# Layer 3 of the last chunk but one: steady tile split against drain tile split in a three-layer product network

## The chip, the cores and the metric

The kernel runs on one core of a Trainium2 chip. The metric is device time in microseconds (us) of one execution; lower is better. All engines of the core are used: TensorE (PE in the profile, with its weight loads as PEld), VectorE (DVE), ScalarE (ACT), GpSimd (POOL) and SyncE's DMA queue (SP).

## The reference

A batch of 512 samples, each with 32 fields of 16 dimensions, goes through three layers. Every layer multiplies all pairs (row h of x, row m of x0) and mixes the products with a weight:

```
z = einsum('bhd,bmd->bhmd', x, x0).reshape(B, h * 32, D)
xk = relu(einsum('oc,bcd->bod', W, z) + b)
x, xk = (xk[:, :half], xk[:, half:])   # layers 1 and 2; layer 3 keeps all of xk as a result
```

The results of the three layers are summed over the 16 dimensions, concatenated (256 values per sample) and multiplied by `Wo`, plus `bo`: one number per sample. W1 is 128 x 1024, W2 and W3 are 128 x 2048, all in float32.

## The kernel before, in words

**Chunks and iterations.** The 512 x 16 columns are cut into 16 chunks of 512 columns (`NCHUNK` = 16, chunks 0 to 15). Iteration i works on layer 1 of chunk i, layer 2 of chunk i-1 and layer 3 of chunk i-2. So iteration 16 has layer 2 of chunk 15 and layer 3 of chunk 14, iteration 17 has layer 3 of chunk 15 alone, and an iteration 18 exists for ScalarE's and VectorE's left-over steps only. Iterations 4 to 13 are a hardware loop, all others are written out.

**Groups.** The contraction of a layer is cut into tiles of 128 rows, and four tiles make a group. Layer 1 has one group (position 0), layer 2 has four (positions 1 to 4), layer 3 has four (positions 5 to 8). A group is called by iteration and position below: 16.6 is the second group of layer 3 of chunk 14, 17.5 the first group of layer 3 of chunk 15.

**What one group costs.** TensorE can multiply a tile as plain float32 ("native", L955), or as a "split" tile: the product z is rounded to a high part (`zh`), the rest is the low part (`zl`), the weight has a high and a low part too, and three matmuls in the reduced type take the place of one in float32: high by high (L961), high by low (L965), low by high (L984). The work of a group passes from engine to engine:

- VectorE makes z from one factor `a_ps` in PSUM and four columns blocks of `b_fac` (L703, called from `product` at L773). Where `by_dve` is 1, the fourth tile's product goes to a PSUM bank, `zx_ps` (L783).
- ScalarE rounds the split tiles of z to `zh` (L552) and, where `by_dve` is 1, copies `zx_ps` to its high part (L558). It also copies the next factors into `a_ps` (L468) and takes the layers' outputs out of PSUM (L506, L517), in an order written out by hand.
- GpSimd makes `zl` = z - zh for the two or three tiles in z (L650). VectorE makes the low part of the tile in `zx_ps` (L800, `subtract`), one group later than the product: it is issued behind the next product.
- TensorE does the native tile (L955), the high parts (L961, L965; L969 for VectorE's tile), then the low parts (L984; L988 for VectorE's tile). The split copy of VectorE's tile at positions 6 and 8 is kept in two buffers of its own, `zh_fourth` and `zl_fourth`.

Three slots of z, zh and zl are used in turn (`RING` = 3): the product of a group waits until GpSimd is done with the group three before.

**Which tiles are split.** The tables are `SPLIT` (split tiles per group), `BY_DVE` (whether VectorE has one of them) and, for layer 3 while the pipeline drains, `DRAIN_SPLIT` and `DRAIN_BY_DVE`:

```
SPLIT = {1: (2,), 2: (3, 3, 3, 3), 3: (3, 4, 3, 4)}
BY_DVE = {1: (1,), 2: (1, 0, 1, 0), 3: (1, 1, 1, 1)}
DRAIN_SPLIT, DRAIN_BY_DVE = (3, 3, 3, 3), (1, 0, 1, 0)
```

In layer 3 of the steady state each group has VectorE's tile, positions 5 and 7 have one native tile and positions 6 and 8 none. In a drain all four positions have one native tile and positions 6 and 8 have no tile of VectorE's. GpSimd has 2, 3, 2, 3 tiles in either case.

**Order at the end.** VectorE's `body(i)` (L814) goes through the positions: product, then the subtract left over from the position before. What is left over from the last position of an iteration (`left_over`, L807) is issued at position 0 of the next. In iteration 17 nothing else is done at position 0; then come `pool12(16)` at position 3 (L676: sum over the dimensions of layer 2's last results) and the product of 17.5. Behind the last group VectorE runs `early_samples` (L678: L683 on 128 x 480 and two of L688 on 64 x 480, the weighted sums of all samples but the last 32), then `pool3(15)` (L696) and the last addition (L859). ScalarE copies the factor for 17.5 and 17.6 at position 3 of iteration 17 (`a_to_psum(3, 0, 15)`), behind its work for 16.8. TensorE's L998 waits for `early_samples`, its last L984 of 17.8 for GpSimd's `zl`.

Which groups take the drain tables is decided by `drains`; `by_dve_of` and `parts_of` read it, and every engine's program calls these.

Of the kernel before, what the change touches and what calls it, by code (L numbers as in the profile page):

```python
# [50 lines left out]
NCHUNK = N // CH  # L51
# [144 lines left out]

def drains(i, layer):

    return layer == 3 and isinstance(i, int) and i >= NCHUNK


def by_dve_of(i, layer, g):

    if i_is(i, 1) and layer == 2:
        return FIRST_BY_DVE[g]
    return DRAIN_BY_DVE[g] if drains(i, layer) else BY_DVE[layer][g]


def parts_of(i, layer, g):

    by_dve = by_dve_of(i, layer, g)
    split = DRAIN_SPLIT[g] if drains(i, layer) else SPLIT[layer][g]
    return GT - split, GT + QUARTER[layer] - by_dve, by_dve
# [840 lines left out]
```

## Time and profile before

| what | us |
|---|---|
| median of 3 runs (446.81 to 446.89) | 446.81 |
| the profiled execution, its own time | 446.51 |
| its span on the core | 444.7 |

The profiled execution is one run. Its span is the time from the first to the last recorded instruction; 1.8 us of its own time lie around that. The chip granted TensorE full clock through the whole span (a mean of 1.0). A timeline row gives the start, the duration, engine, line, operation, the tiles written and read with their shape, the number of merged instructions, and in brackets the idle time before it with what ended it. Neighbouring instructions of VectorE and ScalarE overlap by about 0.1 us in the records (the next begins while the last one's end is still being written), so the pitch from start to start is a little less than the duration.

### The profile page before, as it was taken

How to read it: one execution, taken by the hardware profiler on the slowest of the kernel's cores; microseconds unless marked ns; L12 is line 12 of the kernel's file. 1: busy time of each engine (PE TensorE's matmuls, PEld its weight loads, DVE VectorE, ACT ScalarE, POOL GpSimd, SP SyncE). 2: the span in 40 equal slices, each digit the busy share in tenths (PEclk: the TensorE clock that was granted, in tenths of full speed). 3: DMA queues.
4: the chain of work that ended last, by engine and by line, in shares of the span. 5: the costliest groups of instructions: out<-in, count | busy, mean ns of one | idle time of the engine just before them, and what ended most of it. 6: DMA issues, size and time to landing. Idle time of an engine off the chain costs nothing.

```text
span 444.7 us, 6101 instructions
## 1 busy us (share of the span) xinstructions
PE 439.1 (99%) x1640; PEld 306.4 (69%) x1640; DVE 418.0 (94%) x406; ACT 327.3 (74%) x427; POOL 406.3 (91%) x149
## 2 busy tenths in 40 slices
PE   8999999999999999999999999999999999999998
PEld 4545667767777776777767776776777777677674
DVE  3679989999999999999999999999999999989997
ACT  1467689869687786968779596886968778685762
POOL 0375899999999999999999999999999999999995
PEclk9999999999999999999999999999999999999999
DMA  8868859447658283774817457382755724331100
GB/s 318 284 231 276 303 162 311 137 172 197 205 143 247 46 238 127 174 227 110 256 49 222 165 165 236 73 238 90 198 203 152 243 49 118 124 61 35 31 18 2
DMA packets 17585, 73.77 MB, mean 166 GB/s; under 512 B 2083, under 2 KB 2211, under 8 KB 13220
## 3 DMA queue, kind: packets, MB, share of 16 engines
q1 hardware_dynamic: 17284, 72.96, 55.1%
q10 hardware_dynamic: 288, 0.66, 0.5%
q8 instruction: 6, 0.10, 0.1%
q14 instruction: 7, 0.06, 0.0%
HBM read 57.35 MB, written 0.00 MB: 129 GB/s over the span
## 4 chain that ended last, share of the span: by engine, by line
PE 84%; DVE 3%; DMA 3%; POOL 3%; issue 3%; ACT 2%; SPq 1%; DVEq 0%; POOLq 0%; ACTq 0%
PE y_ps L955 16%; PE y_ps L984 15%; PE y_ps L961 15%; PE y_ps L965 15%; PE y_ps L969 8%; PE y_ps L977 6%; PE y_ps L988 5%; POOL zl L650 3%; DMA w_raw<-w_dram 2%; PE y_ps L931 2%; DMA shifted<-x_dram 1%; DVE z L703 1%; DVE a_rep L688 1%; ACT zh L552 1%; PE y_ps L880 0%
## 5 line engine op out<-in xcount | busy, mean ns | idle before, releaser
L650 POOL TENSOR_TENSOR zl<-z,zh 128x1536 fp32r<-128x1536 f32 (+1 forms) x139 | 397.8, 2901 | 17.8 <-ACT zh L552 17.0
L703 DVE TENSOR_TENSOR z<-a_ps,b_fac 128x1536 f32<-128x1536 f32 (+3 forms) x134 | 244.0, 1826 | 12.7 <-PE y_ps L977 7.3
L552 ACT ACTIVATE zh<-z 128x1536 fp32r<-128x1536 f32 (+1 forms) x139 | 173.3, 1246 | 90.7 <-DVE z L703 90.2
L961 PE MATMUL y_ps<-zh,w_high 128*128 128x512 f32 x339 | 171.9, 507 | 0.0
L965 PE MATMUL y_ps<-zh,w_low 128*128 128x512 f32 x339 | 132.8, 392 | 0.0
L984 PE MATMUL y_ps<-zl,w_high 128*128 128x512 f32 x339 | 106.9, 411 | 0.6 <-POOL zl L650 0.6
L955 PE MATMUL y_ps<-z,w_raw 128*128 128x512 f32 x194 | 98.9, 591 | 0.0
L961 PEld LDWEIGHTS y_ps<-zh,w_high 128*128 128x128 f32 x339 | 63.7, 188 | 33.7 <-issue 19.2
L965 PEld LDWEIGHTS y_ps<-zh,w_low 128*128 128x128 f32 x339 | 63.8, 188 | 33.2 <-issue 23.3
L984 PEld LDWEIGHTS y_ps<-zl,w_high 128*128 128x128 f32 x339 | 63.2, 188 | 21.9 <-issue 7.2
L703 DVE TENSOR_TENSOR zx_ps<-a_ps,b_fac 128x512 f32<-128x512 f32 x90 | 61.8, 687 | 0.0
L800 DVE TENSOR_TENSOR zl<-zx_ps,zh 128x512 fp32r<-128x512 f32 x63 | 42.7, 678 | 0.0
L955 PEld LDWEIGHTS y_ps<-z,w_raw 128*128 128x128 f32 x194 | 36.4, 188 | 9.0 <-issue 1.0
L468 ACT ACTIVATE a_ps<-a_rep 128x512 f32<-128x512 f32 x62 | 36.7, 591 | 1.2 <-DMA a_rep<-x_sb 1.2
L558 ACT ACTIVATE zh<-zx_ps 128x512 fp32r<-128x512 f32 x63 | 36.8, 584 | 0.4
L517 ACT ACTIVATE results<-y_ps,cols_sb 64x512 f32<-64x512 f32 (+2 forms) x48 | 32.2, 674 | 6.2 <-PE y_ps L984 5.4
L703 DVE TENSOR_TENSOR z<-x_ps,shifted 128x1024 f32<-128x1024 f32 x30 | 35.1, 1211 | 1.6 <-PE y_ps L955 1.4
L977 PE MATMUL y_ps<-z,w_sum 128*128 128x512 f32 x60 | 28.3, 594 | 0.0
L988 PE MATMUL y_ps<-zl,w_high 128*128 128x512 f32 x63 | 24.8, 394 | 0.0
L969 PE MATMUL y_ps<-zh,w_low 128*128 128x512 f32 x63 | 24.7, 392 | 0.0
L969 PE MATMUL y_ps<-zh,w_high 128*128 128x512 f32 x63 | 24.5, 389 | 0.0
L506 ACT ACTIVATE x_sb<-y_ps,cols_sb 64x512 f32<-64x512 f32 x31 | 21.0, 676 | 4.3 <-PE y_ps L988 3.9
(63 smaller groups left out, 270.8 us busy)
## 6 DMA issues: line engine op xcount, KB each, us to landing
b_fac<-xb_dram SPq DMA_DIRECT2D x13, 2048.0 KB, 10.4
a_rep<-x_sb SPq DMA_DIRECT2D x62, 256.0 KB, 4.0
shifted<-xt_dram SPq DMA_DIRECT2D x15, 1024.0 KB, 6.8
b_fac<-xb_dram SPq DMA_DIRECT2D x6, 1024.0 KB, 9.9
shifted<-xt_dram SPq DMA_DIRECT2D x15, 256.0 KB, 7.9
shifted<-x_dram SPq DMA_DIRECT2D x2, 512.0 KB, 6.0
w_raw<-w_dram SPq DMA_DIRECT2D x1, 640.0 KB, 8.4
w_raw<-w_dram SPq DMA_DIRECT2D x1, 576.0 KB, 8.6
```

The lines of the kernel that those rows point to most:

```text
L552: nc.scalar.activation(zh[:, slot, 0:end - native, :], z[:, slot, native:end, :], ACT.Copy).then_inc(zh_ready, 1)
L558: nc.scalar.activation(dve_part("high", pos, slot, end - native), zx_ps[:, ZX_BANK[pos], :], ACT.Copy).then_inc(zxh_ready, 1)
L650: nc.gpsimd.tensor_tensor(zl[:, slot, 0:end - native, :], z[:, slot, native:end, :], zh[:, slot, 0:end - native, :].bitcast(F32), ALU.subtract
L703: return nc.vector.tensor_tensor(dst, factor.unsqueeze(1).to_broadcast(list(dst.shape)), others, ALU.mult)
L800: nc.vector.tensor_tensor(low, zx_ps[:, ZX_BANK[pos], :], high.bitcast(F32), ALU.subtract).then_inc(zxl_ready, 1)
L955: mm = nc.tensor.matmul(y, w_raw[layer][:, (natives + splits).index((g, t)), :], z[:, slot, t, :], start=(g == 0 and t == 0), stop=False)
L961: mm = nc.tensor.matmul(y, wh[layer][:, w, :], zh[:, slot, t, :], start=(g == 0 and t == 0 and not front), stop=False)
L965: mm = nc.tensor.matmul(y, wl[layer][:, w, :], zh[:, slot, t, :], start=False, stop=False)
L969: mm = nc.tensor.matmul(y, weights[layer][:, x_weights, :], dve_part("high", pos, slot, x_part), start=False, stop=False)
L977: mm = nc.tensor.matmul(y, w_raw[layer][:, (natives + splits).index((g, t)), :], z[:, slot, t, :], start=False, stop=False)
L984: mm = nc.tensor.matmul(y, wh[layer][:, w, :], zl[:, slot, t, :], start=False, stop=end_here)
L988: mm = nc.tensor.matmul(y, weights, dve_part("low", pos, slot, x_part), start=False, stop=last)
```

## The change

One comparison in `drains` is changed, so that layer 3 of iteration 16 (chunk 14) no longer takes the drain tables, while iteration 17 (chunk 15) still does:

```
 def drains(i, layer):
 
-    return layer == 3 and isinstance(i, int) and i >= NCHUNK
+    return layer == 3 and isinstance(i, int) and i > NCHUNK
```

Groups 16.5 and 16.7 are the same by either table. Groups 16.6 and 16.8 change: from one native tile and three tiles split by ScalarE and GpSimd, to no native tile, three tiles split by ScalarE and GpSimd, and a fourth split by VectorE.

## Rows read from the trace of the kernel before

**Rows 1.** The page: span, then busy time, share of the span and instructions of each engine.

```profile
span 444.7 us, 6101 instructions
PE 439.1 (99%) x1640; PEld 306.4 (69%) x1640; DVE 418.0 (94%) x406; ACT 327.3 (74%) x427; POOL 406.3 (91%) x149
```

**Rows 2.** Stretch 430 to 435: length, busy time by engine, PE clock, DMA share, GB/s.

```profile
430.00:435.00 5.00, 5.00 (x21) 3.72 (x20) 5.00 (x6) 2.96 (x5) 5.00 (x3) 1.00 0.00 0
```

**Rows 3.** Timeline of GpSimd: groups 16.2, 17.5, 17.6, 17.7 and 17.8.

```profile
407.27 3.52 POOL L650 TENSOR_TENSOR zl<-z,zh 128x1536 fp32r<-128x1536 f32 x1 [0.83 <-ACT zh L552]
...
428.20 2.42 POOL L650 TENSOR_TENSOR zl<-z,zh 128x1024 fp32r<-128x1024 f32 x1
430.55 3.53 POOL L650 TENSOR_TENSOR zl<-z,zh 128x1536 fp32r<-128x1536 f32 x1
434.00 2.44 POOL L650 TENSOR_TENSOR zl<-z,zh 128x1024 fp32r<-128x1024 f32 x1
436.36 3.70 POOL L650 TENSOR_TENSOR zl<-z,zh 128x1536 fp32r<-128x1536 f32 x1
```

**Rows 4.** Timeline of VectorE: product of 16.7 to product of 17.5.

```profile
417.43 1.74 DVE L703 TENSOR_TENSOR z<-a_ps,b_fac 128x1536 f32<-128x1536 f32 x1
419.10 0.69 DVE L703 TENSOR_TENSOR zx_ps<-a_ps,b_fac 128x512 f32<-128x512 f32 x1
419.69 2.28 DVE L703 TENSOR_TENSOR z<-a_ps,b_fac 128x2048 f32<-128x2048 f32 x1
421.89 0.68 DVE L800 TENSOR_TENSOR zl<-zx_ps,zh 128x512 fp32r<-128x512 f32 x1
422.49 0.67 DVE L665 TENSOR_REDUCE pooled<-results 64x32 f32<-64x512 f32 x1
424.01 1.76 DVE L703 TENSOR_TENSOR z<-a_ps,b_fac 128x1536 f32<-128x1536 f32 x1 [0.86 <-ACT a_ps L468]
```

**Rows 5.** Timeline of VectorE: the sums behind the last group.

```profile
434.73 1.98 DVE L683 TENSOR_SCALAR a_rep<-pooled,cols_sb 128x480 f32<-128x480 f32 x1
436.81 3.76 DVE L688 SCALAR_TENSOR_TENSOR a_rep<-pooled,cols_sb,a_rep 64x480 f32<-64x480 f32 x1
440.61 0.71 DVE L688 SCALAR_TENSOR_TENSOR a_rep<-pooled,cols_sb,a_rep 64x480 f32<-64x480 f32 x1
```

**Rows 6.** Timeline of ScalarE: rounding of 16.2, 16.8 (with the copy behind it) and 17.6.

```profile
405.64 1.49 ACT L552 ACTIVATE zh<-z 128x1536 fp32r<-128x1536 f32 x1 [1.25 <-DVE z L703]
...
422.00 1.49 ACT L552 ACTIVATE zh<-z 128x1536 fp32r<-128x1536 f32 x1 [0.73 <-DVE z L703]
423.40 0.58 ACT L468 ACTIVATE a_ps<-a_rep 128x512 f32<-128x512 f32 x1
...
428.60 1.49 ACT L552 ACTIVATE zh<-z 128x1536 fp32r<-128x1536 f32 x1 [0.76 <-DVE z L703]
```

**Rows 7.** Timeline of TensorE: start of groups 15.8, 16.1, 16.8, 17.5; the last low parts.

```profile
396.89 0.39 PE L961 MATMUL y_ps<-zh,w_high 128*128 128x512 f32 x1
...
399.66 1.02 PE L955 MATMUL y_ps<-z,w_raw 128*128 128x512 f32 x2
...
426.30 1.02 PE L955 MATMUL y_ps<-z,w_raw 128*128 128x512 f32 x2
...
428.55 0.85 PE L984 MATMUL y_ps<-zl,w_high 128*128 128x512 f32 x3
429.23 1.02 PE L955 MATMUL y_ps<-z,w_raw 128*128 128x512 f32 x2
...
440.25 0.86 PE L984 MATMUL y_ps<-zl,w_high 128*128 128x512 f32 x3
```

**Rows 8.** Timeline, all engines: the turn from iteration 15 to iteration 16.

```profile
398.41 1.48 ACT L552 ACTIVATE zh<-z 128x1536 fp32r<-128x1536 f32 x1
...
399.79 0.57 ACT L558 ACTIVATE zh_fourth<-zx_ps 128x512 fp32r<-128x512 f32 x1
...
400.46 0.69 DVE L800 TENSOR_TENSOR zl_fourth<-zx_ps,zh_fourth 128x512 fp32r<-128x512 f32 x1 [1.39 <-ACT zh_fourth L558]
```

## The prediction

> **What bounds the kernel now.** The page comes first: over the whole span TensorE is busy 99% of the time, VectorE 94%, GpSimd 91% [rows 1]. That says that TensorE sets the pace on average; it does not say who sets it in the last 30 us, where the change is. So the second view is the busy time by stretch: in a stretch of the drain, PE, DVE and POOL are all busy for 5.00 of 5.00 us [rows 2]. Three engines are within a few hundredths of each other, and only the rows of each can say who waits for whom. The timeline of GpSimd shows a pitch of 2.35 us for a group with two tiles (428.20 to 430.55) and of 3.45 us for one with three (430.55 to 434.00) [rows 3]: 5.80 for a pair. TensorE takes 2.93 us per group (426.30 to 429.23), 5.86 for a pair [rows 7]. It reaches the low parts of 16.8 at 428.55, some 0.3 after GpSimd had finished them and gone on to 17.5 (428.20) [rows 3, 7], and those of 17.8 at 440.25, 0.19 after GpSimd's end at 436.36 + 3.70 = 440.06 [rows 3, 7]. So GpSimd and TensorE run abreast, GpSimd a fifth of a microsecond ahead.
>
> The end itself hangs on GpSimd. VectorE's three sums behind the last group are the rows to look at: the same L688 on the same 64 x 480 shape takes 3.76 us the first time and 0.71 the second [rows 5]. The first ends at 440.57, which is 0.51 after GpSimd's last subtraction (440.06); the second runs with GpSimd idle. L683 likewise lasts 1.98 us and ends at 436.71, 0.35 after GpSimd went from 17.7 to 17.8 at 436.36 [rows 3, 5]. I read this as VectorE being held off by a GpSimd instruction that is under way, for operations that read and write SBUF only. Then the chain is: rounding of 17.6, GpSimd's 17.6, 17.7 and 17.8 back to back, L688 twice, the two last matmuls, the output. The Trainium skill's page "SBUF — State Buffer", section "Who interferes with whom", says that a VectorE instruction with two SBUF inputs, or one in a 2-port mode, and a GpSimd instruction that reads SBUF exclude each other, the later one blocking in full; the 3.76 against 0.71 us agree.
>
> **The change, part by part.** Groups 16.6 and 16.8 change, two of each of the following.
>
> *TensorE.* A native tile goes and a split tile comes. A group of four split tiles has 12 matmuls and took 2.77 us (396.89 to 399.66); a group with one native tile 2.93 [rows 7]. That is 0.16 us less, 0.32 for both. None of it reaches the end: in 16.8 TensorE now gets to the low parts after 8 matmuls of 2.77 / 12 = 0.23, at 426.30 + 1.84 = 428.14, and GpSimd's result is there only at about 428.2. TensorE waits, then has four low parts in place of three (0.92 us) and ends at about 429.2 to 429.3, where it ended before (429.23). 16.6 goes the same way. Taken as 0. Both ends for the range: 0 and -0.32.
>
> *GpSimd.* Three tiles per group, as before, only at another place in the slot. 0.
>
> *ScalarE.* The rounding keeps its size; a copy of `zx_ps` to its high part is added in each group (0.57 us; it starts 0.10 before the rounding ends) [rows 8]. In 16.6 it lies in time in which ScalarE would wait for VectorE's next product anyway; those waits are 0.7 us and more where a row shows one [rows 6]. In 16.8 it is on the path: VectorE waits for it.
>
> *VectorE.* By pitch the product of four tiles costs 2.20 us (419.69 to 421.89). It becomes a product of three (1.67, 417.43 to 419.10), the one into `zx_ps` (0.59, to 419.69) and a subtract (0.60, 421.89 to 422.49) [rows 4]: 2.86, so 0.66 more per group. The subtract of 16.6 is issued behind the product of 16.7; the subtract of 16.8 comes at position 0 of iteration 17, with no product ahead of it, and stands ahead of `pool12(16)` and the product of 17.5. The same spot one iteration earlier shows what that costs: VectorE stood idle for 1.39 us until ScalarE had the high part [rows 8].
>
> **No DMA is added or moved**, and no queue of SyncE waits for these groups: all inputs are in SBUF by then. The spread of layer 2's last output, which feeds the copy at 423.40, is issued from an activation that follows the rounding of 16.6 and keeps its place.
>
> **The sum.** I follow the clock of the profiled execution.
>
> 1. The product of 16.7 started at 417.43 behind 2.20 + 0.60. Now 16.6 has 1.67 + 0.59 + 0.60 there: 417.49. Then 16.7 takes 1.67 + 0.59, the subtract of 16.6 0.60: the product of 16.8 starts at 420.35 (before 419.69). Its three tiles are there at +1.75 = 422.10, against 421.97 before.
> 2. ScalarE starts 0.03 later, 422.13, and ends the rounding at 423.62; the copy starts 0.10 before that, 423.52, and ends at 424.09.
> 3. VectorE's subtract of 16.7 ends at 420.35 + 1.67 + 0.59 + 0.68 = 423.29. It then idles some 0.9 us, until 0.10 after the copy (399.79 + 0.57 = 400.36 to 400.46 [rows 8]): 424.19. Subtract 0.60, `pool12(16)` 0.60: the product of 17.5 starts at 425.39. Before: 424.01, itself held for 0.86 us by ScalarE's copy into `a_ps` [rows 4, 6]. The step is **+1.38**. It eats the old idle time; the factor copy, now at about 424.0 to 424.6, is in time.
> 4. From 424.01 to 434.73 VectorE's program is unchanged and shows no further idle time, so the rounding of 17.6 ends at 428.60 + 1.49 + 1.38 = 431.47 [rows 6]. GpSimd starts 0.14 after a rounding that it waits for (405.64 + 1.49 = 407.13 to 407.27 [rows 3, 6]): 431.61, against 430.55. **+1.06**: 0.32 of the 1.38 was slack. 17.5 on GpSimd starts 0.2 late by the same rule, which 17.6 covers.
> 5. 17.7 and 17.8 follow at pitches of 3.45 and 2.36, with 17.8's rounding done 0.1 to 0.3 us ahead of need. GpSimd ends at 441.12. L683 (arriving at 436.11, still in the middle of GpSimd's 17.7) and L688 are held as before, and TensorE's last low parts come 1.0 late too. Both chains at the end move by 1.06.
>
> Profiled execution: 446.51 + 1.06 = 447.57. It ran 0.30 under the median of the three runs, so the median goes to 446.81 + 1.06 = **447.87 us**, +0.24%.
>
> Bounds of the unseen step, the wait at position 0 of iteration 17: at the least it costs nothing, and VectorE pays only 2 x 0.66 = 1.32 less the old 0.86 idle, +0.46, of which 0.32 is slack: +0.14, 446.95. At the most it is as long as the 1.39 of the turn before instead of my 0.9 [rows 8]: +1.06 + 0.49 = +1.55, 448.36. I take the value from the chain of step 3, since ScalarE had two extractions in its way at 398.41 and has none at 422.13.
>
> **The rivals.** A difference of 0.2% (0.89 us) is about what a measurement of this kernel can tell from no change.
>
> *A: the turn costs less.* ScalarE's copy comes sooner than worked out, or slack in GpSimd's queue takes more of it. For it: the slack of 17.6 was read as a difference of starts, and 0.17 us less puts the result under the bound. Against it: every term is a repeated duration. 446.95 to 447.6, middle 447.3. Chance 0.20.
>
> *B: TensorE decides, so not slower.* If the low parts are never waited for, the 2 x 0.16 us saved on TensorE are seen at the end: 446.49. It decides only where TensorE's next group start is later than GpSimd's result for it, at the last low parts, and VectorE's slip must stay within the 0.32 us of slack of 17.6. For it: TensorE has 99% [rows 1] and no wait at 440.25 [rows 7]. Against it: the product of 17.5 can't be earlier than ScalarE's copy for 16.8 plus two VectorE steps. Chance 0.08, of which 0.03 beyond 0.2% by something I don't see.
>
> *C: VectorE's own program sets the end.* If L683 and L688 are long in themselves and not held by GpSimd, the full +1.38 passes through: 448.19. For it: the rows show next to no idle time of VectorE around these sums. Against it: 0.71 us for the same L688 [rows 5]. By the Trainium skill's rule on the shared port, cited above, L688 is held and this case falls away. Chance 0.10.
>
> That the change does nothing can be left out: iteration 16 is written out with a constant number, so the comparison sees it.
>
> **How the numbers follow.** My forecast has 0.62, A 0.20, B 0.08, C 0.10. Slower by over 0.2% needs over 447.70: most of the forecast (0.6) and all of C, less a little: 0.69. Within 0.2%: A, most of B and the low edge of the forecast: 0.28. Faster: 0.03. The range 447.1 to 448.4 takes in the forecast, C, the upper bound and the upper two thirds of A, and leaves out B and A's low end.
>
> **What the profile after would show.** VectorE's subtract to `zl_fourth` between the last subtract of 16.7 and `pool12(16)`, with about 0.9 us idle before it, ended by ScalarE's high part; the product of 17.5 with no idle time before it, 1.4 us later than 424.01; GpSimd with idle time, ended by ScalarE, ahead of 17.5 (0.2) and 17.6 (0.9); TensorE with short waits on GpSimd at the low parts of 16.6 and 16.8 and a longer one, about 0.7, in 17.6. L688 must again end about 0.5 after GpSimd's last instruction. The prediction is wrong if GpSimd's last instruction does not start about 1.06 later, or if the end does not follow it.

## The result and the profile after

The changed kernel took 447.40 us in the median of 20 runs (446.78 to 449.02), the kernel before 446.76 in 20 runs (445.76 to 447.23). The ratio is 1.0018, with a 95% interval of 1.0011 to 1.0025: slower by 0.8 us (0.5 to 1.1). The ratio is not the one of the two medians: these lie 0.64 us apart, the means of the runs 0.80. The forecast was +1.06 us, 447.87, so the median came out 0.47 below it. The direction and the path are those of the forecast; the size is about three quarters of it, and just under the 0.2% that was taken as the bound of "no change".

The page of the changed kernel, its first two lines, against [rows 1]:

```profile
span 445.6 us, 6113 instructions
PE 439.6 (99%) x1642; PEld 306.9 (69%) x1642; DVE 419.0 (94%) x410; ACT 328.4 (74%) x429; POOL 406.4 (91%) x149
```

The totals say next to nothing: no engine gained more than about 1 us. The timelines do. All times of one profile start with that run's own start, so a mark is needed: the product of 16.5 on VectorE, the last product ahead of the groups that differ. It starts at 411.58 here and at 411.78 in the profile before:

```profile
411.78 1.75 DVE L703 TENSOR_TENSOR z<-a_ps,b_fac 128x1536 f32<-128x1536 f32 x1
```

VectorE, timeline, to set beside [rows 4] (the second row is the subtract of 16.6, the fifth that of 16.8):

```profile
411.58 1.75 DVE L703 TENSOR_TENSOR z<-a_ps,b_fac 128x1536 f32<-128x1536 f32 x1
...
419.56 0.68 DVE L800 TENSOR_TENSOR zl_fourth<-zx_ps,zh_fourth 128x512 fp32r<-128x512 f32 x1
420.15 1.75 DVE L703 TENSOR_TENSOR z<-a_ps,b_fac 128x1536 f32<-128x1536 f32 x1
...
422.42 0.68 DVE L800 TENSOR_TENSOR zl<-zx_ps,zh 128x512 fp32r<-128x512 f32 x1
424.01 0.69 DVE L800 TENSOR_TENSOR zl_fourth<-zx_ps,zh_fourth 128x512 fp32r<-128x512 f32 x1 [0.91 <-ACT zh_fourth L558]
424.62 0.67 DVE L665 TENSOR_REDUCE pooled<-results 64x32 f32<-64x512 f32 x1
425.21 1.74 DVE L703 TENSOR_TENSOR z<-a_ps,b_fac 128x1536 f32<-128x1536 f32 x1
```

The idle time of 0.86 ahead of the product of 17.5 is gone; in its place stands 0.91 ahead of the subtract of 16.8, and the sum and the product queue behind that. From the mark the product of 17.5 starts at 425.21 - 411.58 = 13.63, before at 424.01 - 411.78 = 12.23: **+1.40**, forecast +1.38.

GpSimd, timeline, 17.5 to 17.8, beside [rows 3]:

```profile
428.20 2.40 POOL L650 TENSOR_TENSOR zl<-z,zh 128x1024 fp32r<-128x1024 f32 x1
431.42 3.51 POOL L650 TENSOR_TENSOR zl<-z,zh 128x1536 fp32r<-128x1536 f32 x1 [0.83 <-ACT zh L552]
434.88 2.40 POOL L650 TENSOR_TENSOR zl<-z,zh 128x1024 fp32r<-128x1024 f32 x1
437.22 3.68 POOL L650 TENSOR_TENSOR zl<-z,zh 128x1536 fp32r<-128x1536 f32 x1
```

GpSimd, which ran from 407.27 without a gap, now has 0.83 us idle ahead of 17.6, ended by ScalarE's rounding. 17.6 starts at 19.84 from the mark (before 18.77): **+1.07**, forecast +1.06. 17.8 starts +1.06.

VectorE's last sums in its timeline, beside [rows 5], and further down TensorE's low parts of 17.6 and 17.8 in the timeline, beside [rows 7]:

```profile
435.92 1.62 DVE L683 TENSOR_SCALAR a_rep<-pooled,cols_sb 128x480 f32<-128x480 f32 x1
437.64 4.51 DVE L688 SCALAR_TENSOR_TENSOR a_rep<-pooled,cols_sb,a_rep 64x480 f32<-64x480 f32 x2
```

The first of the two L688 in the chain of waits (start, duration):

```profile
437.64 3.77 DVE a_rep L688
```

```profile
434.98 0.97 PE L984 MATMUL y_ps<-zl,w_high 128*128 128x512 f32 x3 [0.46 <-POOL zl L650]
...
440.97 0.94 PE L984 MATMUL y_ps<-zl,w_high 128*128 128x512 f32 x3
```

L683 has become 0.36 us shorter by starting later: it still ends some 0.3 after GpSimd went from 17.7 to 17.8. That is where the 0.3 us by which VectorE slipped more than GpSimd was swallowed, so the end follows GpSimd's +1.06 and not VectorE's +1.40. The end (the later end of L624 and L859) is 32.37 after the mark, before 31.33: **+1.04**. In both it is that of L624; ScalarE's timeline, here and before:

```profile
443.30 0.65 ACT L624 ACTIVATE x_sb<-y_ps,bo_sb 1x480 f32<-1x480 f32 x1 [0.52 <-PE y_ps L998]
```

```profile
442.46 0.65 ACT L624 ACTIVATE x_sb<-y_ps,bo_sb 1x480 f32<-1x480 f32 x1 [0.48 <-PE y_ps L998]
```

Between the two profiled executions the edit thus costs 1.04 us, as worked out. Between the many timed runs it costs 0.8. The experiments below were made for the first number; one of them, the control, shows something that may explain the gap to the second.

### The profile page after: what moved, and what is told of

The parts are those of the page before. It is cut to its first block, busy times and chain, and to the rows that moved or that the text cites. A ratio compares the mean times of both kernels' runs of the same rounds, so it can differ in the third digit from the quotient of the medians.

```text
span 445.6 us, 6113 instructions
## 1 busy us (share of the span) xinstructions
PE 439.6 (99%) x1642; PEld 306.9 (69%) x1642; DVE 419.0 (94%) x410; ACT 328.4 (74%) x429; POOL 406.4 (91%) x149
## 4 chain that ended last, share of the span: by engine, by line
PE 86%; DVE 4%; issue 3%; POOL 3%; DMA 2%; ACT 2%; SPq 1%; DVEq 0%; POOLq 0%; ACTq 0%
PE y_ps L955 16%; PE y_ps L984 15%; PE y_ps L961 15%; PE y_ps L965 15%; PE y_ps L969 8%; PE y_ps L977 6%; PE y_ps L988 5%; POOL zl L650 2%; DMA w_raw<-w_dram 2%; PE y_ps L901 2%; DVE z L703 2%; PE y_ps L931 2%; DVE a_rep L688 1%; ACT zh L552 1%; PE y_ps L880 0%
## 5 line engine op out<-in xcount | busy, mean ns | idle before, releaser
L650 POOL TENSOR_TENSOR zl<-z,zh 128x1536 fp32r<-128x1536 f32 (+1 forms) x139 | 397.9, 2900 | 18.4 <-ACT zh L552 17.6
L955 PE MATMUL y_ps<-z,w_raw 128*128 128x512 f32 x190 | 96.8, 591 | 0.0
L703 DVE TENSOR_TENSOR zx_ps<-a_ps,b_fac 128x512 f32<-128x512 f32 x92 | 63.5, 690 | 0.0
L955 PEld LDWEIGHTS y_ps<-z,w_raw 128*128 128x128 f32 x190 | 35.7, 188 | 8.8 <-issue 1.0
```

The source lines that it names most:

```text
L650: nc.gpsimd.tensor_tensor(zl[:, slot, 0:end - native, :], z[:, slot, native:end, :], zh[:, slot, 0:end - native, :].bitcast(F32), ALU.subtract
L703: return nc.vector.tensor_tensor(dst, factor.unsqueeze(1).to_broadcast(list(dst.shape)), others, ALU.mult)
L955: mm = nc.tensor.matmul(y, w_raw[layer][:, (natives + splits).index((g, t)), :], z[:, slot, t, :], start=(g == 0 and t == 0), stop=False)
```

## The experiments

The chain through GpSimd was my theory: VectorE's slip, less 0.32 of slack, shows as GpSimd's slip, and the end follows. The rivals were VectorE's own program setting the end, busy time alone counting, and TensorE deciding.

All shifts below are against the profile before, from a mark that both kernels share: the product of 16.5 on VectorE, or, where that moves itself, TensorE's native matmul at the start of group 15.3 (L955 at 388.13 before). "End" is the later end of L624 and L859.

| run | product 17.5 | GpSimd 17.6 | GpSimd 17.8 | end | ratio, 95% interval |
|---|---|---|---|---|---|
| the change | +1.40 | +1.07 | +1.06 | +1.04 | 1.0018 (1.0011 to 1.0025) |
| after_again | +1.39 | +1.05 | +1.04 | +1.00 | 1.0017 (1.0007 to 1.0027) |
| only_second | +0.66 | +0.34 | +0.36 | +0.32 | 1.0001 (0.9992 to 1.0010) |
| only_fourth | +0.74 | +0.40 | +0.40 | +0.38 | 1.0001 (0.9993 to 1.0010) |
| subtract_behind | +0.62 | +0.90 | +0.90 | +0.87 | 1.0013 (1.0005 to 1.0022) |
| two_more | +0.26 | +0.04 | +0.05 | +0.02 | 0.9990 (0.9980 to 0.9999) |
| four_more | +1.44 | +1.10 | +1.11 | +1.07 | 1.0011 (1.0002 to 1.0021) |
| no_last_low | +0.01 | +0.04 | left out | -0.78 | 0.9977 (0.9962 to 0.9993) |
| before_copy | +0.01 | +0.02 | +0.03 | +0.43 | 1.0008 (0.9988 to 1.0028) |
| drain_from_15 | | | | -0.24 | 0.9984 (0.9975 to 0.9993) |
| turn_only | | | | -0.41 | 0.9988 (0.9978 to 0.9998) |
| turn_second | | | | -0.58 | 0.9978 (0.9968 to 0.9988) |
| turn_after | | | | -0.74 | 0.9978 (0.9969 to 0.9988) |

**The change once more.**

> The changed kernel once more, beside the others. Times are counted from the start of the product of 16.5 on VectorE, because the profile after began that product 0.20 us earlier than the one of before. Chain through GpSimd (my theory): GpSimd's 17.8 and the end 1.05 us later than before, L688 again 3.8 then 0.7 us. Rival (VectorE's own program sets the end, L683 and L688 long by themselves): end 1.38 later. Time 446.8 + 0.8 to 1.05.

End +1.00, median 447.37 us; L683 took 1.60 us and the two of L688 4.51. The first result is repeated to 0.05 us.

**One group at a time.** `only_second` and `only_fourth` give iteration 16 tables of its own, with 16.6 or 16.8 alone on the steady split:

```
+    if layer == 3 and i_is(i, NCHUNK):
+        return (1, 1, 1, 0)[g]        # only_fourth: (1, 0, 1, 1)
...
+    if layer == 3 and i_is(i, NCHUNK):
+        split = (3, 4, 3, 3)[g]       # only_fourth: (3, 3, 3, 4)
```

> Only 16.6 takes the steady split, 16.8 keeps its native tile. Theory: VectorE has 0.66 us more ahead of the product of 16.8, whose rounding, and the factor copy behind it, and so the product of 17.5, come 0.66 later; of that 0.32 is slack ahead of GpSimd's 17.6: end +0.34. Rival of VectorE's own program: +0.66. Rival that only VectorE's busy time counts and the old idle 0.86 takes it up: 0.

> Only 16.8 takes the steady split. Theory: the product of 16.8 starts where it did (0 later); its three tiles are ready 0.53 sooner, rounding and copy end about 1.47 + 0.48 behind that, the subtract waits for the copy, then 0.60 for it and 0.60 for the sum: product of 17.5 +0.72, GpSimd's 17.6 and the end +0.40. VectorE idle ahead of the subtract about 0.9. VectorE's own program: +0.72. Only busy time counts: 0.

VectorE in `only_second` (timeline), then GpSimd's 17.6:

```profile
424.87 1.76 DVE L707 TENSOR_TENSOR z<-a_ps,b_fac 128x1536 f32<-128x1536 f32 x1 [0.86 <-ACT a_ps L472]
```

```profile
431.09 3.52 POOL L654 TENSOR_TENSOR zl<-z,zh 128x1536 fp32r<-128x1536 f32 x1 [0.26 <-ACT zh L556]
```

The idle 0.86 is still there, in full. So it was no slack that VectorE's work could fill: ScalarE's rounding and copy, which end it, moved along with the product of 16.8 by the same 0.66. The rival that only busy time counts wants an end at 0, and the trace has +0.32, so it falls here. The timed runs alone could not tell: 1.0001 for either kernel of this pair, with 0.07% (0.3 us) inside both intervals. In `only_fourth` VectorE waits ahead of the subtract instead:

```profile
423.65 0.69 DVE L804 TENSOR_TENSOR zl_fourth<-zx_ps,zh_fourth 128x512 fp32r<-128x512 f32 x1 [0.91 <-PE y_ps L988]
```

The row names TensorE as what ended the wait, but the same wait is put down to ScalarE's `zh_fourth` in the changed kernel, at the same length; the instruction waits for both, and ScalarE's copy ends at 423.55 (422.98 + 0.57), just ahead of 423.65. The two shifts, 0.66 and 0.74, add up to the 1.40 of the change on VectorE; on GpSimd 0.34 and 0.40 add up to 0.74 only and not to 1.07, because each pays the slack of 0.3 for itself. Half an edit here costs a third.

**The subtract elsewhere.** `subtract_behind` is the changed kernel with the subtract of 16.8 behind the product of 17.5:

```
+                    if waiting and i_is(i, NCHUNK + 1) and pos < 5:
+                        if pos == 3:
+                            pool12(i - 1)
+                        continue
                     if waiting:
                         subtract(*waiting)
```

> The changed kernel, but the subtract of 16.8 is issued behind the product of 17.5 and not at position 0. Theory: the product of 17.5 is then held only by ScalarE's factor copy, +0.65 over before (the change has +1.38), the one of 17.6 stands behind the subtract as well, +1.25, so GpSimd's 17.6 and the end +0.9: the change's end less 0.15. VectorE's own program: +1.25. If the stall at position 0 alone were the cost, it would fall to +0.3 or less.

VectorE, timeline:

```profile
424.71 1.76 DVE L703 TENSOR_TENSOR z<-a_ps,b_fac 128x1536 f32<-128x1536 f32 x1 [0.75 <-ACT a_ps L468]
426.38 0.69 DVE L703 TENSOR_TENSOR zx_ps<-a_ps,b_fac 128x512 f32<-128x512 f32 x1
426.98 0.68 DVE L800 TENSOR_TENSOR zl_fourth<-zx_ps,zh_fourth 128x512 fp32r<-128x512 f32 x1
```

The wait for the high part is gone; VectorE waits 0.75 for ScalarE's copy of the factor in its place, and only 0.17 us of the end is won. The product of 17.5 is 0.8 earlier than in the change, but the one of 17.6 gets the subtract in front of it. The end follows how late the product of 17.6 is (+1.21 here, +1.38 in the change), wherever the subtract of 0.6 stands.

**A ruler.** `two_more` and `four_more` are the kernel before with two or four more sums on VectorE ahead of the product of 17.5, into a spare tile:

```
+        spare = sb("spare", [P, 64])                # four_more: 128
...
+                    if pos == 3 and i_is(i, NCHUNK + 1):
+                        dve.wait_ge(results_ready[2], i - 1)
+                        for n in range(2):          # four_more: 4
+                            pool_dims(results12, spare, RESULTS[2], n)
```

> The kernel before with two more sums of 64 x 512 (0.60 us pitch each, into a spare tile) on VectorE ahead of the product of 17.5. Theory: of 1.20 us, the old idle takes 0.86, so the product of 17.5 is 0.3 later, which is under the 0.32 of slack ahead of GpSimd's 17.6: end 0. VectorE's own program: +0.3.

> The same with four such sums. Theory: 2.40 less 0.86 idle, product of 17.5 +1.5, GpSimd's 17.6 and the end +1.2. VectorE's own program: +1.5. Slope between this and two_more on GpSimd's 17.6: 1.2.

The product of 17.5 on VectorE, in `two_more` and in `four_more` (their marks are at 412.04 and 411.53):

```profile
424.53 1.74 DVE L704 TENSOR_TENSOR z<-a_ps,b_fac 128x1536 f32<-128x1536 f32 x1
```

```profile
425.20 1.74 DVE L704 TENSOR_TENSOR z<-a_ps,b_fac 128x1536 f32<-128x1536 f32 x1
```

These sums don't move ScalarE's copy, so here the 0.86 is real slack, and 0.3 more lies ahead of GpSimd's 17.6: 1.2 us of added work moved the end by 0.02, 2.4 us by 1.07. Four sums give the same end as the whole change (+1.44 on the product, +1.10 on GpSimd) without touching TensorE, ScalarE's work or the split. A slip of VectorE by this much is enough for the whole cost of the change.

The ratio of `two_more`, 0.9990, lies under 1, though its end in the trace is at +0.02, and the other edited kernels also came out 0.2 to 0.6 us cheaper in time than in the trace. The control below was run for that.

**Who holds whom.** `no_last_low` leaves the low parts of 17.8 out of the sum: GpSimd's subtraction for 17.8 and TensorE's three matmuls with it.

```
+                    if i_is(i, NCHUNK + 1) and g == GROUPS[3] - 1:
+                        continue              # GpSimd, ahead of its waits
...
+                        mm = nc.tensor.matmul(y, wl[layer][:, w, :], zh[:, slot, t, :], start=False,
+                                              stop=(i_is(i, NCHUNK + 1) and g == GROUPS[3] - 1 and t == end - native - 1))
+                    if i_is(i, NCHUNK + 1) and g == GROUPS[3] - 1:
+                        mm.then_inc(group_used, 1)
+                        continue              # TensorE, behind the high parts
```

> The kernel before without the last group's low parts: GpSimd leaves out its subtraction for 17.8 and TensorE the three low-part matmuls of 17.8. Theory (VectorE's SBUF-only operations are held by a GpSimd instruction under way): L683 still ends 0.35 after GpSimd's 17.7, or where that now ends, but both L688 take 0.7 us and end 3 us sooner; TensorE ends 0.7 sooner, so the end is 0.7 sooner. Rival (L688 long by itself): the first L688 still 3.8 us and the end unchanged.

VectorE, timeline:

```profile
434.53 1.97 DVE L685 TENSOR_SCALAR a_rep<-pooled,cols_sb 128x480 f32<-128x480 f32 x1
436.60 1.46 DVE L690 SCALAR_TENSOR_TENSOR a_rep<-pooled,cols_sb,a_rep 64x480 f32<-64x480 f32 x2
```

L683 is as long as before, since 17.7 still runs on GpSimd; the two of L688 take 1.46 together in place of 4.50. With no GpSimd instruction under way they are this short: VectorE's own program isn't what is long. The end comes 0.78 sooner, as expected (0.7).

**The control.** `before_copy` is the kernel before, unedited.

> The kernel before, unedited, measured as an edited one would be. In the runs so far each edited kernel came out 0.2 to 0.4 us cheaper against the kernel before than its own end counted from the product of 16.5 says. If that is something of the comparison or of the start of a run and not of the edits, this ratio is as far under 1 (0.9992 or so); if not, it is 1.0000 within 0.0005.

The interval (0.9988 to 1.0028) is too wide to say anything of 0.0008; one of the twelve runs took 451.82. The medians, 446.75 and 446.79, give no sign that an unedited copy comes out cheaper. But the profile of this run was worth more than its time. VectorE, then GpSimd's 17.7 and 17.8, both timelines:

```profile
434.85 5.44 DVE L683 TENSOR_SCALAR a_rep<-pooled,cols_sb 128x480 f32<-128x480 f32 x1
440.40 1.46 DVE L688 SCALAR_TENSOR_TENSOR a_rep<-pooled,cols_sb,a_rep 64x480 f32<-64x480 f32 x2
```

```profile
434.16 2.42 POOL L650 TENSOR_TENSOR zl<-z,zh 128x1024 fp32r<-128x1024 f32 x1
436.51 3.52 POOL L650 TENSOR_TENSOR zl<-z,zh 128x1536 fp32r<-128x1536 f32 x1
```

It is the same kernel as in [rows 5], and up to 434.8 the starts of these two engines are the same to 0.04 us from the mark. Then L683 doesn't get in between 17.7 and 17.8: it is held until 17.8 is done as well (5.44 us), and all three sums run behind GpSimd's last instruction. L998 starts 0.43 later from the mark, and so does the end. So **the kernel before has two ends, 0.43 us apart**, and the profile on which the sum was built shows the earlier one. In both profiles of the changed kernel, and in those of `only_second`, `only_fourth`, `subtract_behind`, `two_more` and `four_more`, L683 got in.

**The opposite step.** `drain_from_15` has `i >= NCHUNK - 1` in `drains`, so that iteration 15 takes the drain tables too (two functions that count VectorE's tiles follow suit).

> The opposite step: the drain tables from iteration 15 on, so for layer 3 of chunks 13, 14 and 15. Theory (TensorE and GpSimd abreast, VectorE only through its lateness): VectorE has 1.3 us less and its 1.39 idle at the turn to iteration 16 is gone, GpSimd's idle 0.83 ahead of 16.2 too, but TensorE has 0.32 us more and only 0.2 us of waits to give back: between -0.2 and +0.3, so no measurable difference. If VectorE's program set the end: -1.0 or more.

The last low parts start at 439.93 - 388.00 = 51.93 from TensorE's mark, before 52.12: 0.19 sooner, within what was expected in the trace, while the time is 0.16% (0.07 to 0.25%), or 0.7 us, under the kernel before, which is more than "no difference". Against the later of the two ends of the kernel before, 0.24 + 0.43 = 0.67 us would be expected. TensorE pays 0.32 for its native tiles and gets back 0.5 of waits, nearly all of it in 16.2 (3.39 us from start to start before, 2.93 here), where 0.2 had been expected. GpSimd now runs without a gap from 388.57, and is 1.2 us ahead of TensorE at the end. In this kernel L683 is held for 5.57 us, at no cost, because TensorE is the later one.

**With GpSimd ahead.** The three last kernels have tables by iteration; 15.8 takes the drain split in all of them, 15.6 keeps the steady one, and iteration 16 has 16.6 and 16.8 on drain (`turn_only`), 16.6 steady (`turn_second`), or both steady (`turn_after`, whose table this is; the count of VectorE's tiles is left out):

```
+OWN = {15: ((3, 4, 3, 3), (1, 1, 1, 0)), 16: ((3, 4, 3, 4), (1, 1, 1, 1)), 17: ((3, 3, 3, 3), (1, 0, 1, 0))}
...
+    return OWN[i][1][g] if layer == 3 and isinstance(i, int) and i in OWN else BY_DVE[layer][g]
```

> Only the last group of iteration 15's layer 3 (15.8) takes the drain tile split besides iterations 16 and 17; 15.6 keeps the steady one. Theory: TensorE sets the end once GpSimd is ahead; drain tables in all of iteration 15 gave 0.19 us on TensorE, and 15.6 back on the steady split takes 0.16 more: the last low parts 0.35 sooner than before, counted from TensorE's work of iteration 14. VectorE's idle 1.39 at the turn to iteration 16 stays away, which is what does it. If VectorE's busy time set the pace, it would be slower than drain_from_15 by 0.66.

> As turn_only, and 16.6 takes the steady split, with 16.8 on the drain one. Theory: VectorE has 0.66 more, GpSimd's 17.6 comes 0.25 later, but GpSimd is over 1 us ahead of TensorE's last low parts there, so TensorE's 0.16 less is seen: last low parts 0.5 sooner than before, time 0.05 to 0.2% under the kernel before. If the slip of VectorE always reaches the end: 0.3 later than turn_only.

> The change studied (16.6 and 16.8 steady) on top of turn_only. Theory: VectorE's stall at the turn to iteration 17 makes the product of 17.5 some 1.4 later than in turn_only and GpSimd's 17.6 some 1.0, but GpSimd had about 1.1 us in hand ahead of TensorE, so the end is only 0 to 0.3 us later than turn_only, against 1.05 for the same edit on the kernel before. If the cost of the edit did not depend on GpSimd's slack: 1.05 later than turn_only.

TensorE's last low parts came 0.36, 0.52 and 0.69 sooner than before. The first two are as expected, though the time of `turn_second` is 0.22% under the kernel before where 0.05 to 0.2% was expected. The third is a miss: 0 to 0.3 later than `turn_only` was expected, and 0.33 sooner was found, which is TensorE's two times 0.16. GpSimd in `turn_after`, and TensorE's last low parts:

```profile
429.79 3.51 POOL L650 TENSOR_TENSOR zl<-z,zh 128x1536 fp32r<-128x1536 f32 x1 [0.18 <-ACT zh L552]
...
435.60 3.68 POOL L650 TENSOR_TENSOR zl<-z,zh 128x1536 fp32r<-128x1536 f32 x1
```

```profile
439.56 0.85 PE L984 MATMUL y_ps<-zl,w_high 128*128 128x512 f32 x3
```

GpSimd's 17.6 in `turn_only`:

```profile
429.44 3.51 POOL L650 TENSOR_TENSOR zl<-z,zh 128x1536 fp32r<-128x1536 f32 x1
```

It starts 41.66 after TensorE's mark in `turn_after` (388.13) and 41.41 in `turn_only` (388.03): 0.25 later, not 1.0. VectorE's product of 17.5 is 0.9 later, not 1.4, and most of that is taken up ahead of GpSimd. GpSimd is done at 439.28, and TensorE takes up the result at 439.56. So the whole cost of the edit disappears in the leads of VectorE over GpSimd and of GpSimd over TensorE, and its gain on TensorE, which the prediction set at nothing, comes through. `turn_after` (445.81 us) is the fastest complete kernel of the study, together with `turn_second` (445.87): 0.22% under the kernel before, with an interval of 0.12 to 0.31%.

## Why the prediction was right, and where it was off

**TensorE gains nothing** (step 1 of the parts): right. Its 2 x 0.16 us appear in the groups and are lost in waits for GpSimd. (The price of 2.77 us for a group of four split tiles was read between 396.89 and 399.66 [rows 7]; by the count of groups these are the starts of 15.6 and 15.7, not of 15.8 and 16.1 as the heading of those rows has it. The duration is that of the same kind of group.) The start of 17.5 on TensorE even came 0.16 later from the mark (429.19 - 411.58 against 429.23 - 411.78), where 0 was forecast: 16.6 took 3.13 us from start to start in place of 2.94, as four low parts now stand behind the wait for GpSimd. The end does not show it.

**The stall at position 0**: 0.91 us measured, "some 0.9" forecast. **The product of 17.5**: +1.40 against +1.38. **Slack 0.32 ahead of 17.6**: 1.40 - 1.07 = 0.33. **GpSimd and both chains at the end**: +1.06 and +1.04 against +1.06. **TensorE's wait in 17.6**: 0.46 by the row against "about 0.7"; from start to start the group took 3.67 us in place of 2.91, 0.76 more. **TensorE's last low parts**: "1.0 late", +0.92. **L688 ends about 0.5 after GpSimd**: the one that is held ends at 441.41 by the chain of waits, GpSimd's 17.8 at 437.22 + 3.68 = 440.90.

**The time** is where it was off: +1.06 was added to the median, and 0.8 was measured. The term that is most likely mis-sized is the starting point. "It ran 0.30 under the median of the three runs, so the median goes to 446.81 + 1.06" assumes that the typical run of the kernel before ends like the profiled one. `before_copy` shows one that doesn't, and ends 0.43 later. Against such a run the change costs 1.04 - 0.43 = 0.61, against the profiled kind 1.04; the measured 0.8 (0.5 to 1.1) is compatible with a mixture of the two, and with either by itself. A mixture also explains why `two_more`, which gives L683 a later start and has the early end in its one profile, measures 0.10% under the kernel before. The medians lean the same way. In the first seven rows of the table L683 got in; their medians, less each one's own shift of the end, lie at 446.30 to 446.50 (447.40 - 1.04 = 446.36 for the change), and the kernel before measured 446.76 to 446.85 beside them, 0.35 to 0.55 more. That is about the whole 0.43, as if the kernel before ended late in most of its runs. But how often it does was not counted: the timed runs have no trace. Nor do the shifts count what happens ahead of the mark, so a difference there isn't ruled out. So the mixture is a reading that fits, not one that was shown. Two profiles show that both ends exist.

**The rivals.** *C, VectorE's own program*: ruled out by `no_last_low`, and by the end at +1.04 behind a product at +1.40. *A, the turn costs less*: the measured median of 447.40 lies in its band (446.95 to 447.6) and nearer to its middle than to the forecast, but not by its mechanism; in the trace the turn costs what was forecast. So the forecast of the path held, and the time stayed in the range with the help of its width. *B, TensorE decides*: false for this kernel and true for the next, `turn_after`. The condition that the prediction put to it, that the slip of VectorE must stay within the slack of 17.6, is met there almost in full: the product slips by 0.9 and 17.6 by 0.25 only. The chance of 0.69 for "slower by over 0.2%" leaned on +0.24% with 0.04% to spare, which an unseen second end of 0.1% could take away; the ratio came out at +0.18%.

## What to carry to other kernels

An edit that trades one engine's work for another's has no price of its own: in the traces the same two groups cost 1.04 us where GpSimd was the late one and gave 0.33 back where it was ahead. Ask first which engine has the lead at the place, and put the lead there before making the trade. And where two engines hold each other off, look at more than one profile before adding a difference to a median: one trace shows one outcome of the race.

## What the runs showed of the hardware

**A race for the way to SBUF at the boundary of two GpSimd instructions.** L683 starts while GpSimd's 17.7 is under way in every profile, and never ends before 17.7 does. Whether it got in before 17.8 went with how long after 17.7's start it started. It got in at 0.73 us (434.73 against 434.00, before), 0.92 (`two_more`) and 1.02 to 1.06 (seven others). It was passed over at 0.69 (`before_copy`, 434.85 against 434.16), 0.65 (`drain_from_15`), 0.53 and 0.40 (`turn_second`, `turn_only`), and then stood until 17.8 was done. So in these thirteen profiles the later start got in and the earlier one lost, with the kernel before on the edge. Why was not found. Where it got in, GpSimd's 17.8 took 3.65 to 3.70 us, where it was passed over 3.48 to 3.58. The Trainium skill's page "SBUF — State Buffer", section "Who interferes with whom", says that whoever issues first gets the shared ports for the whole instruction. The traces agree for an instruction under way (L683 ends 0.32 us after 17.7 gives way to 17.8 in the changed kernel), and show that at the boundary to the next one first come is not always first served.

**Where a part of the scatter comes from.** The 20 runs of the kernel before differ by 1.5 us (445.76 to 447.23). In the profiles a part of such a difference arises before 30 us, where ScalarE waits for the load of W3; between these two profiles the shift of 0.18 us that it leaves there (26.08 against 25.90) is still 0.20 at the marks. ScalarE, timeline of the changed kernel:

```profile
25.90 0.95 ACT L531 ACTIVATE w_high<-w_raw 128x896 fp32r<-128x896 f32 x1
```

and of the kernel before, which began its work 0.1 us sooner (ScalarE's first rounding at 10.03 against 10.14) and still rounded the weights later:

```profile
26.08 0.95 ACT L531 ACTIVATE w_high<-w_raw 128x896 fp32r<-128x896 f32 x1 [0.30 <-DMA w_raw<-w_dram]
```

This is the 0.20 us between the marks (411.58 and 411.78), and the reason why spans of two profiles can't be compared to a tenth without a mark.
